# Attention of a two-layer block: value copies, maxima splitting and their transposes move between engines

**Profile.** The page is one execution under the profiler, slowest core; times in us unless marked ns, Lnnn a source line. Parts: engine busy times, 40 slices in busy tenths (PEclk is TensorE's granted clock), DMA queues, the critical chain, the costliest instruction groups (busy, mean ns, idle before and its releaser), DMA issues.

```text
span 886.8 us, 12611 instructions
## 1 busy us (share of the span) xinstructions
PE 760.4 (86%) x4320; PEld 412.4 (47%) x4320; DVE 787.2 (89%) x737; ACT 686.8 (77%) x1302; POOL 294.2 (33%) x225
## 2 busy tenths in 40 slices
PE   7899999999899999988766576777667899999998
PEld 3412222222222122225554365665656788888886
DVE  6897999999999999997997989999999886988765
ACT  2506888888888788786456899999997688888884
POOL 3841241111111111110010568898867612422000
PEclk9957999999999999999888879999898999999999
DMA  4314451212022110030002234565544203222101
GB/s 118 96 32 113 117 135 49 81 51 63 16 85 75 37 40 13 15 86 1 1 1 101 95 119 154 186 232 177 183 168 143 73 24 96 78 77 72 68 17 47
DMA packets 49619, 73.99 MB, mean 83 GB/s; under 512 B 11708, under 2 KB 35588, under 8 KB 48916
## 3 DMA queue, kind: packets, MB, share of 16 engines
q1 hardware_dynamic: 44052, 69.91, 24.5%
q0 software_dynamic: 5504, 3.28, 1.8%
HBM read 61.50 MB, written 11.45 MB: 82 GB/s over the span
## 4 chain that ended last, share of the span: by engine, by line
PE 47%; DVE 26%; ACT 13%; issue 10%; POOL 3%; DMA 0%; DVEq 0%; ACTq 0%; POOLq 0%
DVE nmax_k L1269 9%; PE ps L1742 7%; PE ps L2006 6%; PE ps L2007 6%; PE ps L2008 6%; PE ps L1715 5%; ACT dtb L1116 5%; PE ps L1685 5%; DVE hst L1441 4%; ACT abar L1090 3%; DVE nmax L1266 2%; PE ps L1674 1%; PE ps L1950 1%; PE ps L1904 1%; PE ps L1803 1%
## 5 line engine op out<-in xcount | busy, mean ns | idle before, releaser
L978 ACT ACTIVATE prob<-ps 128x512 f32<-128x512 f32 x512 | 271.1, 599 | 80.2 <-PE ps L1715 79.2
L1269 DVE TENSOR_REDUCE nmax_k<-ps 128x2 f32<-128x1024 f32 x224 | 262.4, 1219 | 11.7 <-PE ps L1685 8.5
L894 POOL TENSOR_TENSOR hc<-hst,cbr 128x1024 f32<-128x1024 f32 x63 | 151.2, 2432 | 42.4 <-DVE hst L1441 20.9
L1441 DVE TENSOR_TENSOR_SCAN hst<-abar,ps 128x1024 f32<-128x1024 f32 x64 | 142.9, 2273 | 6.5 <-PE ps L1904 3.8
L1742 PE MATMUL ps<-prob,vq 128*16 128x512 f32 x1024 | 137.1, 607 | 0.1
L1555 DVE TENSOR_TENSOR act_l<-act_t,act_h 128x1024 fp32r<-128x1024 f32 x64 | 92.3, 1452 | 35.1 <-ACT act_h L1213 35.0
L1715 PE MATMUL ps<-qs,ks 50*128 50x512 bf16 x512 | 118.6, 395 | 4.5 <-ACT prob L978 3.3
L855 POOL DMA_DIRECT2D qs<-nmax_t x64 | 35.9, 567 | 239.7 <-DVE nmax_t L1287 239.1
L1116 ACT ACTIVATE dtb<-dtxt,bt 128x128 f32<-128x128 f32 x352 | 107.5, 395 | 2.7 <-PE ps L1904 2.7
L1715 PEld LDWEIGHTS ps<-qs,ks 50*128 50x128 bf16 x512 | 31.0, 93 | 153.2 <-ACT prob L978 116.6
L1209 ACT ACTIVATE act_t<-ps,b1t 128x512 f32<-128x512 f32 x128 | 82.0, 682 | 25.1 <-PE ps L2008 25.1
(11 more groups left out here) (229 smaller groups left out, 1103.2 us busy)
## 6 DMA issues: line engine op xcount, KB each, us to landing
cbr<-s_dram SPq DMA_DIRECT2D x64, 512.0 KB, 3.9
gate<-c_dram SPq DMA_DIRECT2D x5, 1024.0 KB, 4.5
o_dram<-o_sb SPq DMA_DIRECT2D x14, 256.0 KB, 2.0
qs<-q_dram SPq DMA_DIRECT2D x32, 96.0 KB, 2.7
ks<-k_dram SPq DMA_DIRECT2D x32, 96.0 KB, 2.6
gate<-c_dram SPq DMA_DIRECT2D x6, 512.0 KB, 3.7
wf<-in_L_ffn_w SPq DMA_DIRECT2D x8, 256.0 KB, 5.2
wfq<-in_L_ffn_w SPq DMA_DIRECT2D x8, 256.0 KB, 4.8
```

The costliest lines, as they stand in the source:

```text
L894: nc.gpsimd.tensor_tensor(hc[:, m % RING], hst[:, m % RING], cbr[:, m % RING], ALU.mult).then_inc(s_hc, 1)
L978: nc.scalar.activation(prob[:, n % 8], ps[:, 4 + (first + n) % 3], ACT.Exp, scale=ATT_SCALE).then_inc(s_exp, 1)
L1269: nc.vector.tensor_reduce(nmax_k[:, half, kk, 2 * pair:2 * pair + 2, qt], ps[:, 2 * pair:2 * pair + 2, :], AX.X, ALU.max, negate=True).the ...
L1441: nc.vector.tensor_tensor_scan(hst[:, m % RING], abar[:, m % RING], inflow_ps(m).rearrange("p k t -> p (k t)"), 0.0, ALU.mult, ALU.add).th ...
```

**Starting point.**

| | us |
|---|---|
| median of three runs | 891.66 |
| the profiled execution's own time | 888.63 |
| its span | 886.8 |
| TensorE matmul busy | 760.4 (86%) |
| VectorE busy | 787.2 (89%) |
| ScalarE busy | 686.8 (77%) |
| GpSimd busy | 294.2 (33%) |
| maxima in passes 1 to 7 (L1269), 224 x 1219 ns | 262.4 busy, 11.7 idle before |
| exps (L978), 512 | 271.1 busy, 80.2 idle before |
| small DMAs of maxima on GpSimd's queue, issue to landing (100 to 200 us) | 1.7 median |
| mean granted TensorE clock, of full speed | 0.933 |

**Reference program.**

```python
x = x + _L0_attn_ref(_layernorm(x, axis=-1), ...)
    def proj(W, bias):
        return (x @ W.T + bias).reshape(b, t, H, HD).transpose(0, 2, 1, 3)
    q, k, v = (proj(Wq, bq), proj(Wk, bk), proj(Wv, bv))
    q = q * cos + rotate_half(q) * sin
    k = k * cos + rotate_half(k) * sin
    attn = jnp.einsum('bhqd,bhkd->bhqk', q, k) * scale
    attn = jax.nn.softmax(attn, axis=-1)
    out = jnp.einsum('bhqk,bhkd->bhqd', attn, v)
    return out.transpose(0, 2, 1, 3).reshape(b, t, d) @ Wo.T + bo
```

**Patch.** It has five parts.

1. Values: the four 128x512 copies of V from PSUM on ScalarE become sixteen 128x128 adds of the bias on VectorE, eight ahead of the fifth RoPE piece and eight after the last. The matmul and the add that had folded the bias of V into that of the output go. GpSimd's value copies and TensorE's first score tile wait for all of V, as before.
2. RoPE: the sine product goes to SBUF instead of back to PSUM, and the next projection waits for the two PSUM reads only.
3. Maxima: the split in high and low goes from VectorE to GpSimd, and the transpose is issued after the first two tiles of the next half.
4. The six `keep_running` matmuls of the lead go.
5. SyncE issues the stores of head groups 2 and 3 later.

```diff
+            def maxima_parts(it, half):
+
+                w = 3 * (2 * it + half)
+                high, low = (nmax_p[:].rearrange("p (m n h q) -> p n h m q", m=2, n=2, h=2)[:, n] for n in range(2))
+                both = nmax[:, half].rearrange("p (h m q) -> p h m q", h=2, m=2)
+                pool.wait_ge(s_nmax, 2 * it + half)
+                pool.wait_ge(s_mstep, w + 1)
+                nc.gpsimd.tensor_copy(high, both).then_inc(s_mstep, 1)
+                pool.wait_ge(s_mstep, w + 2)
+                nc.gpsimd.tensor_tensor(low, both, high, ALU.subtract).then_inc(s_mstep, 1)
+
             def store_maxima(it, p, half):
 
+                maxima_parts(it, half)
...
-            def values(g):
-                b, k0 = divmod(4 * g, KT)
-                act.wait_ge(s_v_ps, g + 1)
-                nc.scalar.activation(v[:, 4 * b:4 * b + 4, k0:k0 + 4, :].rearrange("p q j c -> p j q c"),
-                                     ps[:, g, :].rearrange("p (j q c) -> p j q c", j=4, c=QC), ACT.Copy).then_inc(s_v, 1)
...
-            dve.wait_ge(s_bvo, 1)
-            nc.vector.tensor_tensor(bo_all[:], bo_all[:], ps[:, 3, 0:D], ALU.add).then_inc(s_bo, 1)
+            def values(g):
+                b, k0 = divmod(4 * g, KT)
+                dve.wait_ge(s_v_ps, g + 1)
+                for j in range(4):
+                    ins = nc.vector.tensor_tensor(v[:, 4 * b:4 * b + 4, k0 + j, :],
+                                                  ps[:, g, j * P:(j + 1) * P].rearrange("p (q c) -> p q c", c=QC),
+                                                  bv_all[:].rearrange("p (q c) -> p q c", c=QC), ALU.add)
+                ins.then_inc(s_v, 1)
 
             for u in range(2 * CHUNKS):
                 c, kind = PIECES[u]
+                if u == CHUNKS:
+                    values(0)
+                    values(1)
...
-                nc.vector.scalar_tensor_tensor(ps[:, 5 + 2 * b], ps[:, 5 + 2 * b], bperm[:, 1, kind:kind + 1],
-                                               sin[:, t0:t0 + BANK], ALU.add, ALU.mult).then_inc(s_turned_rope, 1)
-                dve.wait_ge(s_turned_rope, u + 1)
-                nc.vector.tensor_tensor(rot[:, b, 1], rot[:, b, 0], ps[:, 5 + 2 * b], ALU.add).then_inc(s_rope, 1)
+                ins = nc.vector.scalar_tensor_tensor(rot[:, b, 1], ps[:, 5 + 2 * b], bperm[:, 1, kind:kind + 1],
+                                                     sin[:, t0:t0 + BANK], ALU.add, ALU.mult)
+                ins.then_inc(s_rope_read, 1)
+                dve.wait_ge(s_rope_read, u + 1)
+                nc.vector.tensor_tensor(rot[:, b, 2], rot[:, b, 0], rot[:, b, 1], ALU.add).then_inc(s_rope, 1)
                 if u == 0:
                     norm_dve_scale(0, 1)
+            values(2)
+            values(3)
+
+            def turn_maxima(done, half):
...
+                nc.vector.transpose(nmax_t[:, half, :], nmax_p[:]).then_inc(s_nmax, 1)
 
             def maxima(it):
...
+                        if n == 2 and not (whole and half == 0):
+                            turn_maxima(2 * it + half - 1, 1 - half)
                         dve.wait_ge(s_score, 32 * it + u + 1)
...
-                    dve.wait_ge(s_mstep, w + 1)
...
-                    nc.vector.tensor_copy(high, both).then_inc(s_mstep, 1)
-                    dve.wait_ge(s_mstep, w + 2)
-                    nc.vector.tensor_tensor(low, both, high, ALU.subtract).then_inc(s_mstep, 1)
...
-                    nc.vector.transpose(nmax_t[:, half, :], nmax_p[:]).then_inc(s_nmax, 1)
...
                 score_half(0, 0, t, 0)
                 score_half(0, 0, t, 1)
-                if t >= PASS_TILES // 2:
-                    keep_running(1, 4)
```

More of the change, by code:

```diff
@@ L134, in build_kernel @@
         sin = sb("sin", [P, SEQ])
-        rot = sb("rot", [P, 2, 2, BANK])
+        rot = sb("rot", [P, 2, 3, BANK])
         rest = sb("rest", [P, 2, BANK])
@@ L144, in build_kernel @@
         wt = sb("wt", [P, 6, D])
-        bqkv = sb("bqkv", [P, 3])
+        bqk = sb("bqk", [P, 2])
         bperm = sb("bperm", [P, 2, 2])
+        bv_all = sb("bv_all", [P, D])
         bo_all = sb("bo_all", [P, D])
@@ L241, in build_kernel @@
         s_proj = sem("s_proj")
-        s_turned_rope = sem("s_turned_rope")
+        s_rope_read = sem("s_rope_read")
         s_rope = sem("s_rope")
@@ L250, in build_kernel @@
         s_v = sem("s_v")
-        s_bvo = sem("s_bvo")
-        s_bo = sem("s_bo")
         s_set = [sem(f"s_set{n}") for n in range(SETS)]
@@ L561, in quant @@
             nc.vector.tensor_tensor(blocks(dst), blocks(q), bc(blk[:, 1], QB), ALU.mult).then_inc(s_quant, 1)
-        N_W = 9
-        N_CONST = 3
+        N_W = 8
+        N_CONST = 4
         N_W34 = 3 + 16 + 6
@@ L582, in _ @@
             sp.dma_start(perm[:], i["perm"].rearrange("n p c -> p n c")).then_inc(s_w, 16)
-            for n, b in enumerate(("bq", "bk", "bv")):
-                sp.dma_start(bqkv[:, n:n + 1], i["L0_attn_" + b].rearrange("(p o) -> p o", o=1)).then_inc(s_w, 16)
+            for n, b in enumerate(("bq", "bk")):
+                sp.dma_start(bqk[:, n:n + 1], i["L0_attn_" + b].rearrange("(p o) -> p o", o=1)).then_inc(s_w, 16)
             sp.dma_start(cos[:], i["cos"]).then_inc(s_const, 16)
             sp.dma_start(sin[:], i["sin"]).then_inc(s_const, 16)
-            sp.dma_start(bo_all[:], i["L0_attn_bo"].rearrange("(o c) -> o c", o=1).to_broadcast([P, D])).then_inc(s_const, 16)
+            for b, t in (("bv", bv_all), ("bo", bo_all)):
+                sp.dma_start(t[:], i["L0_attn_" + b].rearrange("(o c) -> o c", o=1).to_broadcast([P, D])).then_inc(s_const, 16)
             def load_ffn_weights():
@@ L682, in _ @@
             load(1, 1)
-            store_group(2)
             def one_pass(it, p, more, again=None, meanwhile=None):
@@ L687, in one_pass @@
                 if it == 0:
+                    store_group(2)
                     group_stored(2)
-                    store_group(3)
                 if it + 2 < PASSES:
@@ L700, in one_pass @@
                     store_out(it, 1)
-                if it == 0:
-                    group_stored(3)
                 if again is not None:
@@ L732, in second_load @@
                 load(2, 2)
+                store_group(3)
+                group_stored(3)
             def second_batch():
@@ L840, in _ @@
                     pool.wait_ge(s_part3, u - 1)
-                nc.gpsimd.tensor_tensor(rest[:, b], rot[:, b, 1], part(u, 0), ALU.subtract).then_inc(s_rest, 1)
+                nc.gpsimd.tensor_tensor(rest[:, b], rot[:, b, 2], part(u, 0), ALU.subtract).then_inc(s_rest, 1)
                 if u % CHUNKS:
@@ L953, in _ @@
                 b = u % 2
-                if u in (CHUNKS, 2 * CHUNKS - 1):
-                    values(0 if u == CHUNKS else 2)
-                    values(1 if u == CHUNKS else 3)
                 act.wait_ge(s_rope, u + 1)
-                nc.scalar.activation(part(u, 0), rot[:, b, 1], ACT.Copy).then_inc(s_part1, 1)
+                nc.scalar.activation(part(u, 0), rot[:, b, 2], ACT.Copy).then_inc(s_part1, 1)
                 if u % CHUNKS:
@@ L1249, in _ @@
                                                cos[:, t0:t0 + BANK], ALU.add, ALU.mult)
-                nc.vector.scalar_tensor_tensor(ps[:, 5 + 2 * b], ps[:, 5 + 2 * b], bperm[:, 1, kind:kind + 1],
-                                               sin[:, t0:t0 + BANK], ALU.add, ALU.mult).then_inc(s_turned_rope, 1)
-                dve.wait_ge(s_turned_rope, u + 1)
-                nc.vector.tensor_tensor(rot[:, b, 1], rot[:, b, 0], ps[:, 5 + 2 * b], ALU.add).then_inc(s_rope, 1)
+                ins = nc.vector.scalar_tensor_tensor(rot[:, b, 1], ps[:, 5 + 2 * b], bperm[:, 1, kind:kind + 1],
[3 more added lines that the diff above has]
+                nc.vector.tensor_tensor(rot[:, b, 2], rot[:, b, 0], rot[:, b, 1], ALU.add).then_inc(s_rope, 1)
                 if u == 0:
                     norm_dve_scale(0, 1)
+            values(2)
+            values(3)
+            def turn_maxima(done, half):
+                dve.wait_ge(s_mstep, 3 * (done + 1))
+                dve.wait_ge(s_nrow[half], 64 * ((done - half) // 2) if isinstance(done, int) else 32 * (done - half))
+                dve.wait_ge(s_prow[half], 64 * ((done - half) // 2) if isinstance(done, int) else 32 * (done - half))
+                nc.vector.transpose(nmax_t[:, half, :], nmax_p[:]).then_inc(s_nmax, 1)
             def maxima(it):
@@ L1270, in maxima @@
                                                     AX.X, ALU.max, negate=True).then_inc(s_max, 1)
-                    w = 3 * (2 * it + half)
                     dve.wait_ge(s_max, 32 * it + 16 * half + 16)
@@ L1277, in maxima @@
                                                 nmax_k[:, half, 1].rearrange("p h q -> p (h q)"), ALU.min).then_inc(s_mstep, 1)
-                    dve.wait_ge(s_mstep, w + 1)
-                    high, low = (nmax_p[:].rearrange("p (m n h q) -> p n h m q", m=2, n=2, h=2)[:, n] for n in range(2))
```

(22 more changed lines are left out.)

**Effect.** Change in run time: +0.73%.

The changed kernel takes 898.6 us (median of 20 runs, 891.18 to 912.28), the kernel before 891.35 us in the same series (886.89 to 899.21). The ratio is 1.0073, with a 95% interval of 1.0044 to 1.0102: slower by 0.7%, 6.5 us.

A forecast was written before the change was run, and what follows sets the result against it. VectorE was taken to set the pace in attention passes 1 to 7, TensorE waiting for it. Maxima -6.5, setup +2.2 and lead -1.0 gave -5.3 us, from 891.7 to 886.4 us, range 881 to 892.

The forecast's parts named there:

- four issues (2.24 us) and a landing of 1.7 us: Maxima rows after the later transpose, ending about 148.0: GpSimd issues and landing give 152.0, just before TensorE's half at 152.4.
- no regular wait: Start of a new half on TensorE: rows land at 152.0, before about 152.4, so no regular wait is expected.
- the way that was named: Lead, strongest way to the other side: missing fillers keep the clock at 0.50, costing 8.7 us, time 895 us.
- The gain a half: Attention, between halves: copy and subtract to GpSimd and a later transpose take some 0.5 us per half off VectorE.
- what it is worth to the kernel: Attention: the gain over about 15 halves, a little lost where TensorE or ScalarE binds, saves 6.5 us.
- The reason: Attention, passes 1 to 7: VectorE sets the pace, with 11.7 us idle before 224 maxima of 1219 ns; TensorE waits.
- The prediction's own sum: Half start: transpose ends about 148.0, four GpSimd issues 2.24 us, landing 1.7 us, giving 152.0 against about 152.4.
- The setup: Before the first score tile: value adds on VectorE, less the dropped bias add and its wait, delay it 2.2 us.
- The value adds: Setup: 16 adds of 128x128 on VectorE, estimated 0.26 us each back to back, eight mostly into idle time.
- The lead: Lead without the six filler matmuls: runs at VectorE's pace until the later maxima hold it, 1 us back.

**Why the prediction was wrong.**

**The main cause: SyncE's order.** The rows are the small DMAs that carry the maxima to the operand `qs` of the second score product. The prediction followed them over GpSimd's queue only, from the transpose over four issues (2.24 us) and a landing of 1.7 us, and said "no regular wait". It gave no price to the moved stores. That is the step that failed. Half of the row DMAs are issued by SyncE, which works in order, and the change puts twelve stores, a wait until they have landed and the loads of pass 3's operands (which need them) ahead of the maxima of pass 1. In the changed trace the rows left 3.9 us after their transpose began, the last of them landed 5.32 us after its issue instead of 1.7, and TensorE stood 7.06 us; the half (the 16 tiles between two transposes) took 29.7 us instead of 19.7. In another half, of 23.4 us, the rows left on time and landed after 4.58 us. The stores' order put into the old kernel alone made it slower by 1.0% (0.3% to 1.7%), with a long half of 28.8 us at the same place. With the old order put back in the changed kernel the ratio went from 1.0073 to 0.9983, 8 us. Sending only the rows of that one half ahead of the wait and the loads, with the stores as late as before, removed the long half and brought 0.9989 (0.9950 to 1.0028).

**The clock multiplied it, but not by the way that was named.** The named way was that the missing filler matmuls keep the clock low for longer. Without them the clock rose some 12 us after the first exp, as before the change; with them put back it took 21 us and the kernel was no faster (1.0107 against 1.0073), and with them in the old kernel with only the late stores it took 16 us. What did cost clock was the stall: in the course of TensorE's 7 us without work the granted clock fell from 1.00 (2.4 GHz) to 0.50 (1.2 GHz) and stayed there from 142 to 155 us. With it 7 us of waiting became 10 us of loss. In the old kernel with only the late stores a wait of 6.87 us was followed by a shorter stretch at 0.50, to 145.1 us, and lost less, 8.7 us.

**The gain a half was right, even low; what it is worth to the kernel was put too high.** Predicted 0.5 us, measured 0.64 us an undisturbed half (pairs of 39.44 us against 40.72). The reason held: VectorE's maxima set the pace. With only this part of the change in the old kernel the median is 887.43 us against 893.01, ratio 0.9964 (0.9922 to 1.0006), 3 us by the ratio where the prediction took 6.5 for this term. In its trace the last exp comes 3.7 us earlier, after 5 us lost in one half of 24.95 us, and 2.9 us are lost behind the attention: from the last exp to the end it takes 488.6 us, before the change 485.7. In all six traces with the split on GpSimd and the later transpose that stretch takes 487.7 to 488.6 us, with the late stores alone 485.5. The prediction had no term for it, and its cause is open; from 20 to 40 us after the last exp the granted clock was 0.74 in those six and 0.83 in the other two. A wait for the rows at the usual half start, which the prediction denied, does appear (weight loads, 15 times, 17.8 us in all with the stores' order put back), yet usual halves stay at 19.5 to 19.9 us, so there it is hidden. The prediction's own sum gives it once SyncE's four issues, 2.65 us, stand in place of GpSimd's 2.24: the rows land at about 152.4 us, when the half begins. It costs where SyncE has a backlog: with the stores' order put back, a half of 24.1 us behind the 16 us in which SyncE issues the scan's weights.

**The setup was undersized.** Predicted +2.2 us for the first score tile, measured +5.1 (39.45 to 44.55), 4.7 of it after the first RoPE product, which itself begins between 17.5 and 19.3 us in traces of one and the same setup. The value adds were sized right (275 ns each, estimated 260). What was left out is the RoPE add: once both its operands lie in SBUF it takes 1118 ns on average instead of 687, and GpSimd's subtraction beside it 1530 instead of 1158. With the sine product put back in PSUM the first tile came 3.3 us earlier, at 41.26, which leaves 1.4 us for the rest of the changed setup. The whole kernel took 0.9997 (0.9951 to 1.0043) with that alone, 6.8 us less; its trace also lacks the half of 29.7 us, so how much of the 6.8 us is the setup's own is open. No run mends both the setup and SyncE's order. The Trainium skill, in "SBUF — State Buffer", section "Who interferes with whom", says that a VectorE instruction with two SBUF inputs contends with a GpSimd instruction that reads SBUF. By that rule the moved operand should slow the add only beside GpSimd, and the trace agrees: the first two adds, with no such GpSimd work at the time, took 0.69 us, the six beside it 1.04 to 1.51.

**The lead was right.** Without the fillers the way from the first reduce to the first exp went from 27.42 to 26.63 us, 0.8 us back where 1 us was predicted.

The sum for the profiled executions, from the second to the last transpose of maxima (14 halves): 287.4 us before, 292.0 after. 14 times 0.64 is 9.0 us won, and the last transpose has no two tiles ahead of it, about 1.2 us; the two long halves lose 13.7. That leaves about 1 us of smaller waits. The spans differ by 18.3 us: these 4.6; 6.3 by which the second transpose comes later (the setup, and the two tiles by which it is moved back); 4.7 between the last transpose and the last exp, where the clock stood at 0.50 from 394.2 to 407.8 us without a wait for the rows, as in no other trace; and 2.7 behind the attention. The medians differ by 7 us.

What stays open: how often the rows miss their time in unprofiled runs, which spread from 891 to 912 us; why the clock rose 12 us after the first exp in six traces and 16 and 21 us in the other two; and what lengthens the stretch behind the attention.

**What to carry to other kernels.**

When a step is moved later, follow its result through every queue that carries it: an engine that issues DMAs works in program order, so a wait for a landing or a block of loads ahead of a small urgent DMA delays it by their whole length. Here four small DMAs of one half at the right place in that order were worth 0.8% (1.0073 to 0.9989), nearly as much as the 9 us that 14 halves won on VectorE. Before moving an operand from PSUM to SBUF to free a bank sooner, look at what GpSimd does in that stretch.

**What the runs showed of the hardware.**

- An elementwise add of 128x512 on VectorE took 687 ns with one operand in PSUM and 0.69 to 1.51 us with both in SBUF, the longer times only beside GpSimd's work, whose own subtraction grew from 1159 to 1530 ns: both engines lose.
- DMAs of 1 KB on SyncE's queue landed about 1.6 to 2.2 us after issue in quiet stretches and 4.2 to 5.4 us after it in five halves where loads of 96 or 128 KB had gone out in the 1.2 us before; in two others, right behind loads of 96 KB, it was 1.6 and 2.5 us. The Trainium skill, in "DMA: Bandwidth & Descriptors", section "Issuing engines are not separate DMA queues", says that DMAs issued by different engines run on the same 16 DMA engines; the traces fit that, with a DMA share of 0.65 in the window of the 5.3 us landing, but no run here separates the two queues.
- TensorE's clock fell to 0.50 after short stalls too: after waits of 2.60, 2.93 and 3.44 us (in the changed kernel and two of its variants) it stood at 0.50 for some 3 to 7 us, after 6.87 us for some 7 us and after 7.06 us for some 13 us; a wait of 1.06 us left it at 1.00. A stall of 2.9 or 3.4 us so became a half of 24.5 or 25.0 us where 19.7 is usual. In one execution it also stood at 0.50 for 13 us with no idle time of TensorE over 1.02 us in the 14 us before.
